# A transformer block and two convolutions: Toeplitz matrices from a compact load of the taps, and the last column group's convolutions as one part

### What is the reference?

```python
def reference(x, ...):                     # x: (32, 16, 64, 64)
    t = _L0_conv_ref(x, ...)               # patch and window attention, output projections, + x
    return _L1_conv_ref(t, w1, b1, w2, b2)

def _L1_conv_ref(x, w1, b1, w2, b2):       # w1, w2: (16, 16, 3, 3)
    out = jax.nn.relu(conv2d_same(x, w1, b1))
    return conv2d_same(out, w2, b2) + x

def _L0_conv_ref(x, ...):
    # patches of 8x8x16 = 1024 features, 16 in each of 4 windows: layernorm, 8 heads
    # (softmax(q k) v, and a depthwise 3x3 on v), @ Wout_p (1024 x 1024)
    # window weights from the pooled image: softmax of 4 windows, the diagonal raised to at least 0.5
    # windows of 32x32x16 = 16384 features: layernorm, @ Wv_w (16384 x 1024), mixed by the weights,
    # depthwise 3x3, @ Wout_w (1024 x 16384)
    return wfeat + wf + x
```

### What was edited?

The taps of both convolutions come in by two loads at the head of SyncE's queue, on 16 partitions. TensorE multiplies them by 0/1 matrices (spread_w) into PSUM; ScalarE copies the result to taps_on, and copies the neighbour rows' blocks from a second bank into toep and toep_beside in 20 pieces. GpSimd builds the three band matrices of each convolution as three masked products and their sums (10 operations of 128 x 384), in scratch space that shares its place with rstd; ScalarE waits for it before it writes rstd. In the output stage the columns beside the middle move with a stride: conv1 of group 1 starts at column 2, conv2 of group 1 at columns 0 and 34, and the last group's conv1 covers columns 27 to 32 and 59 to 64, its conv2 26 to 33 and 58 to 65, each as one part with a left and a right piece of different width for the ReLU, the addition and the store. conv2 of group 6 moves from the last head's product of group 7 to behind the last transpose, and its addition on VectorE behind the halo copies of group 7.

```diff
 CONV2_AT, TRANSPOSE_AT, CONV1_AT = 0, 1, 6
-LAST_CONV1_AT, LAST_CONV2_AT = 3, 7
+LAST_CONV1_AT = 3
...
+def conv1_part(i):
     if i == 0:
-        return [(1, 2)]
+        return 0, WS + 1, 2, ((0, 2), (0, 2))
+    if i == 1:
+        return 2, WS, GC + 1, ((0, GC + 1), (0, GC + 1))
     if i < GROUPS - 1:
-        return [(GC * i - 1, GC)]
-    return [(0, 1), (GC * i - 1, GC + 1)]
-def conv2_parts(i):
-    if i == 0:
-        return []
+        return GC * i - 1, WS, GC, ((0, GC), (0, GC))
+    return GC * i - 1, WS, GC + 2, ((0, GC + 2), (0, GC + 1))
+def conv2_part(i):
+    if i == 1:
+        return 0, WS + 2, GC, ((0, GC), (0, GC))
+    if i == 2:
+        return GC, WS, GC + 2, ((0, GC + 2), (2, GC + 2))
     if i < GROUPS - 1:
-        return [(GC * i - 2, GC)]
-    return [(0, 2), (GC * i - 2, GC + 2)]
+        return GC * i - 2, WS, GC, ((0, GC), (0, GC))
+    return GC * i - 2, WS, GC + 4, ((0, GC + 4), (0, GC + 2))
+def pieces(part):
+    col, stride, _, (left, right) = part
+    if left == right:
+        return [(col + left[0], stride, 2, left[1] - left[0], 0, left[0])]
+    return [(col + h * stride + lo, stride, 1, hi - lo, h, lo) for h, (lo, hi) in enumerate((left, right))]
+def finished(i):
...
         mean_s = sb("mean_s", [NT])
+        toep_tmp = place("toep_tmp", here[0], [3, P])
...
+        taps_in = place("taps_in", qT_at, [2, 9 * C])
+        spread_w = place("spread_w", probsT_at, [2, P])
+        taps_on = place("taps_on", vtok_at, [2, 9 * C])
...
+        def columns(t, col, stride, wins, n, shift=0, rows=slice(0, P)):
+            v = t[rows, 1 + col + shift:1 + col + shift + n, :]
+            return bass.AP(v.tensor, v.offset, [v.ap[0], [stride * RB, wins], [RB, n], [1, RB]])
+        def whole(part):
+            return part[0], part[1], 2, part[2]
+        def in_bank(bank, part, piece):
+            n = part[2]
+            wins, cols, h, lo = piece[2:]
+            return bank[:, 0:2 * n * RB].rearrange("p (h k) -> p h k", h=2)[:, h:h + wins, lo * RB:(lo + cols) * RB]
...
+            for v in range(2):
+                sp.dma_start(taps_in[0:C, v, :].rearrange("p (w k) -> p w k", w=3), a["wc"][v]).then_inc(s_taps, 16)
             for n in range(2):
...
+            done(gp.memset(spread_w[0:C, :, :], 0.0))
+            for odd in range(2):
+                sv = spread_w[0:C, odd, :].rearrange("p (a e c) -> p a e c", e=2, c=C)[:, :, odd, :]
+                ins = gp.affine_select(out=sv, in_=sv, compare_op=ALU.not_equal, fill=1.0, base=0, pattern=[[0, PS // 2], [-1, C]], channel_multiplier=1)
+            ins.then_inc(s_spreadw, 1)
+            done(gp.memset(is_row[:, :], 1.0))
+            done(gp.affine_select(out=is_row[:, :], in_=is_row[:, :], compare_op=ALU.is_ge, fill=0.0, base=C, pattern=[[-C, PS + 2]], channel_multiplier=1))
+            gp.affine_select(out=is_row[:, :], in_=is_row[:, :], compare_op=ALU.is_ge, fill=0.0, base=-1, pattern=[[C, PS + 2]], channel_multiplier=-1).then_inc(s_tmasks, 1)
+            gp.memset(toep[:, :, 3:5, :], 0.0)
+            gp.memset(toep_beside[:, :, :], 0.0).then_inc(s_tpad, 1)
...
-            done(gp.memset(toep_beside[:, :, :], 0.0))
-            def kernel_row(v, kw, kh):
-                return a["wc"][v, :, kw, (2 - kh) * C:(3 - kh) * C]
-            for v in range(2):
-                for pi in range(PS):
-                    lo, hi = max(pi - 1, 0), min(pi + 2, PS)
-                    pool.dma_start(toep[pi * C:pi * C + C, v, 0:3, lo * C:hi * C],
-                                   a["wc"][v, :, :, (lo - pi + 1) * C:(hi - pi + 1) * C]).then_inc(s_toep, 16)
-            for kw, quad, k in ((0, 0, 3), (1, 64, 3), (2, 0, 4)):
-                pool.dma_start(toep[quad + C:quad + 2 * C, 0, k, 0:C], kernel_row(0, kw, 0)).then_inc(s_toep, 16)
-                pool.dma_start(toep[quad + 32:quad + 32 + C, 0, k, P - C:P], kernel_row(0, kw, 2)).then_inc(s_toep, 16)
...
-                for row in range(2):
-                    pool.dma_start(toep_beside[quad + row * C:quad + row * C + C, k, C:2 * C], kernel_row(0, kw, row)).then_inc(s_toep, 16)
-                    at = quad + 32 + row * C
-                    pool.dma_start(toep_beside[at:at + C, k, 0:C], kernel_row(0, kw, 1 + row)).then_inc(s_toep, 16)
+            pool.wait_ge(s_tcp, 1)
...
+                    if j == 0:
+                        done(gp.tensor_tensor(out=out_v, in0=w, in1=m, op=ALU.mult))
+                    else:
+                        done(gp.tensor_tensor(out=tmp_v, in0=w, in1=m, op=ALU.mult))
+                        done(gp.tensor_tensor(out=out_v, in0=out_v, in1=tmp_v, op=ALU.add))
+            pool.sem_inc(s_tmain, 1)
             pool.wait_ge(s_used, PLACE["w_v", H - 1] + 1)
             for t in (y_sb, z_sb):
                 gp.memset(t[:, 0, :], 0.0)
...
+            pe.wait_ge(s_spreadw, 1)
+            pe.wait_ge(s_taps, 32)
+            even, odd = [spread_w[0:C, e, :] for e in range(2)]
+            for e in range(2):
+                ins = mm(banks[B_TAPS][:, 0:2 * 9 * C], spread_w[0:C, e, :], taps_in[0:C, :, :].rearrange("p v k -> p (v k)"), start=e == 0, stop=e == 1)
+            ins.then_inc(s_tpe, 1)
+            def taps_of(j, v):
+                return taps_in[0:C, v, :].rearrange("p (w j c) -> p w j c", w=3, j=3)[:, :, j, :]
+            for at, groups in enumerate(([(odd, 2, 0)], [(odd, 2, 1)], [(even, 0, 0)], [(even, 0, 1)],
+                                         [(even, 2, 0), (odd, 1, 0)], [(even, 1, 0), (odd, 0, 0)])):
+                for k, (w, j, v) in enumerate(groups):
+                    ins = mm(banks[B_ROWS][:, at * 3 * C:(at + 1) * 3 * C].rearrange("p (w c) -> p w c", w=3), w, taps_of(j, v),
+                             start=k == 0, stop=k == len(groups) - 1)
+            ins.then_inc(s_tpe, 1)
             pe.wait_ge(s_meanw, 1)
...
+                        ins = mm(banks[B_C1X][32 * g:32 * g + 32, 0:n * 2 * BL], toep_beside[:, k, :],
+                                 windows(src, at, shift)[g], start=k == 0, stop=k == 4)
                 ins.then_inc(s_c1x, 1)
-                for lo, n, o in parts_of(banks[B_C1], conv1_parts(i)):
-                    for k, src, shift in taps:
-                        ins = mm(o, toep[:, 0, k, :], flat(halves(src, lo, n, shift)), start=k == 0, stop=k == 4)
...
             def conv2(i):
                 pe.wait_ge(s_z, i + 1)
                 if i >= 2:
-                    pe.wait_ge(s_fin, i - 1)
-                for lo, n, o in parts_of(banks[B_C2], conv2_parts(i)):
-                    for kw in range(3):
-                        mm(o, toep[:, 1, kw, :], flat(halves(z_sb, lo, n, kw - 1)), start=kw == 0, stop=False)
-                    pe.wait_ge(s_hzv, i + 1)
-                    ins = mm(o, toep[0:96, 1, 3, :], flat(halves(halo_z, lo, n, 0, slice(0, 96))), start=False, stop=True)
-                ins.then_inc(s_c2, 1)
+                    pe.wait_ge(s_fin, finished(i - 1))
+                at = whole(conv2_part(i))
+                o = banks[B_C2][:, 0:2 * at[3] * RB].rearrange("p (h k) -> p h k", h=2)
+                for kw in range(3):
+                    mm(o, toep[:, 1, kw, :], flat(columns(z_sb, *at, kw - 1)), start=kw == 0, stop=False)
+                pe.wait_ge(s_hzv, i + 1)
+                mm(o, toep[0:96, 1, 3, :], flat(columns(halo_z, *at, 0, slice(0, 96))), start=False, stop=True).then_inc(s_c2, 1)
...
+                            pe.wait_ge(s_tmain, 1)
+                            pe.wait_ge(s_tside, 1)
                             pe.wait_ge(s_cpad, 1)
                         conv1(i - 1)
-                    if i == GROUPS - 1 and h == LAST_CONV2_AT:
-                        conv2(i - 1)
             window_out_transpose(GROUPS - 1)
+            conv2(GROUPS - 2)
             conv1(GROUPS - 1)
             conv2(GROUPS - 1)
...
+            act.wait_ge(s_tpe, 1)
+            af(taps_on[:, :, :].rearrange("p v k -> p (v k)"), banks[B_TAPS][:, 0:2 * 9 * C], ACT.Copy).then_inc(s_tcp, 1)
+            act.wait_ge(s_tpe, 2)
+            act.wait_ge(s_tpad, 1)
+            rows = banks[B_ROWS][:, 0:6 * 3 * C].rearrange("p (s w c) -> p s w c", s=6, w=3)
+            def from_rows(out, quad, at, kw):
+                return af(out, rows[quad:quad + 32, at, kw, :], ACT.Copy)
+            for kw, quad, k in ((0, 0, 3), (1, 64, 3), (2, 0, 4)):
+                from_rows(toep[quad:quad + 32, 0, k, 0:C], quad, 0, kw)
+                from_rows(toep[quad + 32:quad + 64, 0, k, P - C:P], quad + 32, 2, kw)
+                from_rows(toep[32 * kw:32 * kw + 32, 1, 3, P - C:P], 32 * kw, 3, kw)
+                from_rows(toep[32 * kw:32 * kw + 32, 1, 3, 0:C], 32 * kw, 1, kw)
+                from_rows(toep_beside[quad:quad + 32, k, C:2 * C], quad, 4, kw)
+                from_rows(toep_beside[quad + 32:quad + 64, k, 0:C], quad + 32, 5, kw)
+            af(toep_beside[0:32, 0:3, C:2 * C], rows[0:32, 2, :, :], ACT.Copy)
```

(107 more changed lines are left out.)

15 lines of the change are left out of this document (3 added, 12 removed).

### What did one profiled run look like?

One profiled execution on the slowest core, in us unless ns is written; L12 is line 12 of the kernel. 1 busy time (PEld: TensorE's weight loads), 2 busy tenths in 40 slices (PEclk: granted clock), 3 DMA queues, 4 the chain that ended last, 5 costly groups with the idle time before them and its releaser, 6 DMA issues.

```text
span 452.4 us, 7992 instructions; the slowest of 8 cores (445.6 to 452.4 us)
## 1 busy us (share of the span) xinstructions
PE 372.0 (82%) x3260; PEld 262.2 (58%) x3260; DVE 229.4 (51%) x502; ACT 142.4 (31%) x400; POOL 55.3 (12%) x113
## 2 busy tenths in 40 slices
PE   0587697999898969999969989558867969959875
PEld 0373484676675747857647667355744735735463
DVE  3586746917737248176354392965354154152221
ACT  1126815115232141142321421325344424422230
POOL 7990000000000000000000003400320020040000
PEclk9969699799999996999979999959988989989979
DMA  7998987999999999999999999998999999999800
GB/s 241 318 318 287 329 296 255 327 319 329 340 335 330 318 343 330 340 322 339 326 323 339 335 321 331 333 337 300 308 334 334 343 345 315 328 327 328 283 13 23
DMA packets 37060, 138.47 MB, mean 306 GB/s; under 512 B 5504, under 2 KB 6336, under 8 KB 36256
## 3 DMA queue, kind: packets, MB, share of 16 engines
q1 hardware_dynamic: 35312, 137.14, 91.4%
q0 software_dynamic: 1712, 0.82, 0.9%
HBM read 136.90 MB, written 1.05 MB: 305 GB/s over the span
## 4 chain that ended last, share of the span: by engine, by line
PE 39%; DMA 35%; DVE 20%; ACT 3%; issue 1%; DVEq 0%; ACTq 0%
DMA ring<-in_w_k 22%; PE pb L634 14%; DMA out_ring<-in_wout_w 11%; PE pb L805 7%; DVE acc L1193 6%; PE pb L846 3%; PE pb L817 3%; PE pb L694 3%; PE pb L739 2%; PE pb L856 2%; DVE sum L1095 2%; DVE y_sb L1290 2%; ACT w_hi L910 1%; DVE ring_lo L1143 1%; DMA x_sb<-in_x 1%
## 5 line engine op out<-in xcount | busy, mean ns | idle before, releaser
L694 PE MATMUL pb<-ring,xs 128*32 128x256 f32 x1024 | 67.6, 398 | 0.0
L1193 DVE SCALAR_TENSOR_TENSOR acc<-vT,consts,acc 128x528 f32<-128x528 f32 (+1 forms) x64 | 57.8, 903 | 1.7
L634 PE MATMUL pb<-fl_hi,w_hi 128*128 128x512 f32 (+1 forms) x176 | 46.7, 412 | 8.5 <-ACT fl_hi L917 3.5
L634 PEld LDWEIGHTS pb<-fl_hi,w_hi 128*128 128x128 f32 x176 | 32.9, 207 | 23.0 <-issue 7.0
L817 PE MATMUL pb<-out_ring,wfT 128*32 128x320 f32 x512 | 41.5, 443 | 5.3 <-DMA out_ring<-in_wout_w 5.2
L634 PE MATMUL pb<-fl_hi,ring_lo 128*128 128x512 f32 (+1 forms) x192 | 43.8, 371 | 0.0
L694 PEld LDWEIGHTS pb<-ring,xs 128*32 128x32 f32 x1024 | 29.5, 112 | 23.3 <-issue 8.2
L1181 DVE TENSOR_REDUCE st<-pb 80x4 f32<-80x512 f32 x8 | 5.5, 688 | 72.9 <-PE pb L665 72.9
L1143 DVE TENSOR_TENSOR ring_lo<-ring,w_hi 128x1024 fp32r<-128x1024 f32 x22 | 26.7, 1223 | 30.6 <-ACT w_hi L910 30.6
L634 PE MATMUL pb<-fl_lo,w_hi 128*128 128x512 f32 (+1 forms) x176 | 39.1, 364 | 1.3 <-DVE fl_lo L1167 1.3
L634 PEld LDWEIGHTS pb<-fl_hi,ring_lo 128*128 128x128 f32 x192 | 35.2, 196 | 5.8
(11 more groups left out here) (194 smaller groups left out, 564.5 us busy)
## 6 DMA issues: line engine op xcount, KB each, us to landing
ring<-in_wv_w SPq DMA_DIRECT2D x128, 512.0 KB, 16.5
out_ring<-in_wout_w SPq DMA_DIRECT2D x64, 640.0 KB, 15.9
ring<-in_wqk_w SPq DMA_DIRECT2D x16, 512.0 KB, 23.2
ring<-in_w_k SPq DMA_DIRECT2D x8, 512.0 KB, 13.0
ring<-in_w_q SPq DMA_DIRECT2D x8, 512.0 KB, 15.9
ring<-in_w_v SPq DMA_DIRECT2D x8, 512.0 KB, 14.7
out_p<-in_wout_p SPq DMA_DIRECT2D x4, 1024.0 KB, 11.0
x_sb<-in_x SPq DMA_DIRECT2D x2, 1024.0 KB, 7.5
```

What stands on the lines that cost most here:

```text
L634: ins = mm(o, w[:, f * D:f * D + D], t[:, f, :].rearrange("p (g t) -> p g t", t=GT)[:, :, tok], start=k == 0 and f == 0, stop=k == 2 and f ...
L694: ins = mm(banks[B_WV][WT * j:WT * j + WT, 0:256], xs[:, q, :], w[:, 256 * j:256 * j + 256], start=q == 0, stop=q == WVW - 1)
L1193: done(v.scalar_tensor_tensor(out=fo, in0=fi, scalar=consts[:, DWP + t:DWP + t + 1], in1=fo, op0=ALU.mult, op1=ALU.add))
```

### How long did it take before?

| what | us |
|---|---|
| median of 2 runs (454.75 to 454.9) | 454.82 |
| the profiled execution's own time | 454.12 |
| span of the slowest core in it (others from 445.6) | 452.4 |
| PE busy / DVE busy / ACT busy / POOL busy | 372.0 / 229.4 / 142.4 / 55.3 |
| mean rate of all transfers | 306 GB/s (138.47 MB) |

### Did it help?

The kernel now needs 1.1% less time.

The changed kernel takes 449.32 us (median of 12 runs) against 454.35 us for the kernel before (median of 10 runs beside them): ratio 0.9891, 95% interval 0.9859 to 0.9923, so 5.0 us faster, with 3.5 to 6.4 us as bounds. The prediction was 450.6 us, 4.2 us faster.

A forecast was written before the change was run, and what follows sets the result against it. The weight stream was taken to set the pace, except at the end, where a TensorE, VectorE and ScalarE chain does. Terms -1.2 - 3.2 - 0.2 + 0.9 - 0.5 = -4.2 us gave 450.6 us, range 447.3 to 454.3.

The forecast's parts named there:

- conv2 of group 6, put into the pause: Kernel's end: conv2 of group 6 fills TensorE's pause of some 2 us, behind which most of conv1's 6.55 us ran at half clock.
- 3.2 us less for conv1: Last group's conv1, merged to 40 and 10 matmuls at full clock: 5.3 us in place of 8.5.
- a clock that stays at half: Counter-case in the last conv1: 10 x 0.64 + 2.0 = 8.4 us, so nothing is won there.
- conv2 of group 6 leaving the chain: Kernel's end: 1.49 + 0.45 us of TensorE moves behind the last transpose, saving about 1.2 us.
- a copy that ends after 0.6 us: Kernel's end: the wf_st copy the last transpose needs runs beside it, ending about 0.6 us after its start.
- The final conv2: Kernel's end: 8 matmuls in place of 16 with the same columns, 0.2 us less.
- Finish and stores: Kernel's end: the finish and the stores stay as before.
- the two issues ahead of the image: Kernel's start: two small loads issued on SyncE at 0.43 us each delay the image, at most 0.9 us more.
- 0.5 us less for the small loads: Weight stream: dropping the 46 Toeplitz loads frees it a little, 0.5 us.
- the forecast net of 0.4 us slower: Kernel's start: at most 0.9 us added by two issues, against 0.5 us saved by dropping the Toeplitz loads.
- the new work of GpSimd and ScalarE fits in front: Ten GpSimd products and twenty ScalarE copies fit before what needs them, since both engines wait there; no time added.
- The feared slowing of VectorE's sums: Opening chain: GpSimd products slow the sums by 2 to 3 us; with conv1's clock staying at half, 456 us.

### Why was the prediction right, and in which terms it was off?

**The outcome.** Forecast was 450.6 us, 4.2 us faster, in a range of 447.3 to 454.3; measured was 449.32 us, 5.0 us faster (3.5 to 6.4). The main cause is the end of the kernel, behind the last load of weights, and in it TensorE's clock: from the start of the last output product to the end, called the tail here, it took 22.0 us on the cores that ended last, and takes 16.2 or 16.3 us on all cores now. Of these 5.7 us, 3.2 are the clock that no longer falls in the last conv1, 1.2 the place of conv2 of group 6, 0.8 the merging of conv1's two parts, and 0.5 the last additions and stores. With this new tail alone and the 46 small loads kept, the ratio was 0.9892, that of the whole change (0.9891); with the building on chip alone it was 1.0011.

**The clock.** The prediction said that the last conv1 ran at half clock behind a pause of TensorE of some 2 us, and that conv2 of group 6, put into the pause, would keep the clock up. That is right: the pause is 0.52 us in place of 2.25, and the clock stays at 1.00. Six matmuls of no use put into the pause of the old kernel made it 2.5 us faster (ratio 0.9946). Over the traces of three kernels that have the pause, conv1 was slowed on 11 of 24 cores; over five kernels that fill it, on none of 40. Where the clock falls, the two-part conv1 loses 1.7 to 3.3 us (on core 0, 8.50 - 5.27 = 3.2). The Trainium skill, "TensorE: Matmul & The Clock Gate", part 1 (the clock gate), says that the half rate is what an idle engine gets and activity lifts it, and that the moment of the change varies from run to run. The trace agrees: the half rate came behind the pause, and one and the same pause of 2.2 us left a core at 1.00 and brought another to 0.52 (0.54 and 0.50 in its two windows).

**What it overlooked.** It read one core, the slowest. On three of eight cores the clock had not fallen, and their tail was 18.8 us. There the change gives 2.6 us and not 5.7. The gain is near the larger number because the time is that of the slowest core, and in the profiled execution of the kernel before the two last cores, 0 and 7, were both ones that had fallen. The whole time gained is a little less than the tail of such a core each time (5.0 of 5.7; with conv2 moved alone, 3.3 of 4.4; with the pause filled by the six matmuls, 2.5 of 2.9). Executions that end on a core that had kept its clock would explain it, but that was not shown.

**The merge.** "3.2 us less for conv1" was mis-sized: 8.50 us became 4.47, so 4.0 less. The 40 narrow instructions took 1.03 us and not 1.6, the ten wide ones 3.44 and not 3.7. The merge's own part, at full clock, is 5.27 - 4.47 = 0.8 us; the other 3.2 us are the clock. The merge does not keep the clock up: with it and without the move the clock still fell on 3 of 8 cores, and cost 1.6 us there. The low clock was shorter on these three (3.4 us) than on most cores of the two-part kernels, but three of the eight that fell there had 3.4 us too, so that the merge shortens it was not shown. The prediction's price for a clock that stays at half, 10 x 0.64 + 2.0 = 8.4, does not follow from its own 0.37 us an instruction, which doubled gives 7.4 + 2.0 = 9.4; the measured 3.44 and 1.03 doubled give 8.9. The reading that nothing would be won in conv1 stands.

**The move.** 1.2 us were forecast for conv2 of group 6 leaving the chain; from the last product to the additions it went from 3.1 to 1.9 us, which is 1.2. The number was right partly by luck. The prediction set TensorE's 1.94 us against a copy that ends after 0.6 us; in the trace the copy and the transposes behind it put 1.1 us on the chain, and 0.4 us came back from a term that it had left out, the addition of conv2 of group 6 on VectorE, which had stood on the chain too. With the move alone all 8 cores had tails of 17.5 to 17.7 us, ratio 0.9929.

**The last conv2, finish and stores.** The final conv2 was to be 0.2 us shorter: it went from 3.76 us to 3.71. Finish and stores were to stay the same, but from the first addition to the end of the span it is 3.2 us in place of 3.7; the second piece has 192 columns where it had 384, and its store 96 KB (2.0 us to landing) where it had 192 KB (2.3).

**The start.** At most 0.9 us more was forecast for the two issues ahead of the image, and 0.5 us less for the small loads. The first mean matmul came 1.1 us later, so that term was near. The second was mis-sized at the start: the 46 loads moved 0.17 MB in 1472 packets and took 5.0% of the engines in the first 45 us, 2.2 us. Without them the first load of w_k, for which ScalarE had sat idle for 2.3 us on the mean of the cores, was there in time; the first product with ScalarE's copy of it began 0.8 us earlier in spite of the later opening. The Trainium skill, "DMA: Bandwidth & Descriptors", specifications, asks for transfers of at least 512 B for full rate; the trace agrees, with 115 B a packet (0.17 MB / 1472) and a share of the time well above the share of the bytes (1.3% of 13.08 MB). At the end neither can be seen: the building on chip alone measured 1.0011 (0.9987 to 1.0034), which is 0.6 us faster to 1.6 us slower, and the forecast net of 0.4 us slower lies inside. With the new tail and the old loads the same product began 2.9 us later than in the changed kernel, at the same ratio. Where in the weight stream the shift of the first 45 us is taken up was not shown.

**GpSimd, ScalarE and VectorE.** That the new work of GpSimd and ScalarE fits in front was right: the ten products ended at 20.5 us, and ScalarE wrote rstd at 32.55. The feared slowing of VectorE's sums by 2 to 3 us did not come: with GpSimd's products running beside them from 10.76 us on they took 7.24 us, against 7.19 before.

### What carries over to other kernels?

Where a chain of small steps ends a kernel, look at TensorE's granted clock in it, on every core: here a pause of 2.2 us cost the next 5 us of matmuls up to 3.3 us more, and work that is due anyhow, put into the pause, is worth both its place on the chain and the clock. Where the slowest of several cores counts, a slowdown that strikes some cores of an execution and not others costs more than its mean. What is won in the first tenth of a kernel that streams its weights may not be there at the end; time that half alone before it is counted.

### What did the runs show of the hardware?

- The same instructions behind the same pause ran at granted clock 1.00 on one core and near 0.52 on another of the same execution; the low stretch lasted from some 3.4 us to 6.8 us. The clock was still full in the pause itself (1.00 on core 0) and fell between 0.2 us before TensorE took up work again and 1.7 us behind it.
- Where the clock had already fallen during the last product, behind waits for the last weights, it was back by conv1: in two of 40 tails of the kernels that fill the pause, at a cost of 0.7 to 0.9 us.
- 18 KB of taps in two loads, queued behind 2 MB of image, landed 10.6 us after their issue; ahead of it, 2.0 us.
- A shift of some 2 us in the first 46 us of a kernel that streams 138 MB of weights and data left at most 0.6 us at its end.
- TensorE took 2.25 + 3.48 us for 20 instructions of 288 and 48 columns at the start of the changed kernel, 0.2 us for each of the narrow ones.
